# Attention values in two column groups, softmax sums apart, means from pair sums

## What was changed

- The value matmuls of the two heads write the two partition halves of oa; the weights are the 64 value columns alone.
- Sums go to ob by matmuls of their own (SM) against 64 columns of ones, one head to each half. Two neighbouring units are added first on VectorE (PA), and SM runs once for both, one group later; the last two units of a pair of heads are summed without an addition.
- Attention is issued in groups of two units: per group the values of two groups before, sums, then scores. NMA has two operations instead of three, NMV one instead of two.
- The mean of a layer norm takes sums of two tiles (one addition instead of two casts), so four matmuls instead of eight.
- Q projections stand on every second place, and what follows them starts four places later; the transposed values use a bank of sp instead of g; the second pair of logarithm and exponential of a layer norm (RSQ) is placed later.

```diff
+    groups = [(u, u + 1) for u in units if u % 2 == 0]
...
+        if AV_LAG <= i < len(groups) + AV_LAG:
+            due.append(groups[i - AV_LAG])
+        now = due if due and not (begins(due[0]) and i < free_from) else []
+        due = due[len(now):]
+        closing = any(ends_pair(u) for u, _ in now)
+        for group in now:
+            slot += [("AV", u) for u in group]
+        slot += [("SM", u) for u in added]
+        added = []
+        for group in now:
+            if closing:
+                slot += [("SM", u) for u in group]
+            else:
+                slot.append(("PA", group[0]))
+                added.append(group[0])
+        if closing:
+            tb, pc, _ = UNITS[now[-1][0]]
+            slot.append(("NMA", tb, pc))
+            scale.append((tb, pc))
+        if i < len(groups):
+            slot += [("AS", u) for u in groups[i]]
         slots.append(slot)
...
-            side.add(kv + 2 + 2 * (oc - oc // 3), ("Q", b, oc, 0), ("Q", b, oc, 1))
+            side.add(kv + 2 + 2 * (oc - QD[sb] * (oc // 3)), ("Q", b, oc, 0), ("Q", b, oc, 1))
...
-        begin = kv + 18.0 - base
+        begin = kv + (18.0 if QD[2] else 22.0) - base
...
-                    E.matmul(OA[:], ONED[:], two(XB, n), start=(dc == 0), stop=(dc == DC - 1))
+                    if dc % 2 == 1:
...
+                        E.matmul(OA[:], ONED[:], two(XB, n // 2), start=(dc == 1), stop=(dc == DC - 1))
...
-                    E.matmul(OA[:, o:512], VA[:, j * 128 + 64:j * 128 + 192], p_t(u, 0, o),
+                    v = VA[:, j * 128 + 64:j * 128 + 128]
+                    E.matmul(OA[0:64, o:512], v, p_t(u, 0, o),
                              start=(j == 0), stop=last, skip_group_check=True)
-                    E.matmul(OB[:, o:512], VA[:, j * 128:j * 128 + 128], p_t(u, 1, o),
+                    E.matmul(OA[64:128, o:512], v, p_t(u, 1, o),
                              start=(j == 0), stop=last, skip_group_check=True).then_inc(t_av, 1)
+                elif kind == "SM":
...
+                    if (u,) in PA_NO:
+                        E.wait_ge(v_pa, PA_NO[(u,)])
...
+                    E.matmul(OB[0:64, o:512], ONE[:, 0:64], p_t(u, 0, o),
+                             start=(j == 0), stop=last, skip_group_check=True)
+                    E.matmul(OB[64:128, o:512], ONE[:, 0:64], p_t(u, 1, o),
+                             start=(j == 0), stop=last, skip_group_check=True).then_inc(t_sm, 1)
...
+                elif kind == "PA":
...
+                    E.tensor_add(p_both(u, o, 512 - o), p_both(u, o, 512 - o),
+                                 p_both(u + 1, o, 512 - o)).then_inc(v_pa, 1)
...
-                    E.activation(T2[0:64, :], OA[64:128, :], AF.Ln).then_inc(a_nm, 1)
-                    E.activation(T2[64:128, :], OB[0:64, :], AF.Ln).then_inc(a_nm, 1)
+                    E.activation(T2[:], OB[:], AF.Ln).then_inc(a_nm, 1)
...
-                    E.tensor_copy(two(XB, n), x_t(ln, tb, dc)).then_inc(p_cs, 1)
+                    E.tensor_add(two(XB, n // 2), x_t(ln, tb, dc - 1), x_t(ln, tb, dc)).then_inc(p_cs, 1)
```

More of the change, by code:

```diff
@@ L31 @@
 AV_LAG = 2
+KV_AT = 12
+QD = (0, 0, 0)
+RSQ_AT = 4
 FIRST_LEAD = 12
@@ L34 @@
 WARM_UP = (8, 1, 20)
-TOGETHER = 2
-NM_LAG = 2
 def chunks_of(tb):
@@ L52, in first_col, with ends_pair, begins @@
     return max(0, j - 4 * tb) * 128
+def ends_pair(u):
+    tb, _, j = UNITS[u]
+    return j >= chunks_of(tb) - 2
+def begins(group):
+    return UNITS[group[0]][2] == 0
 def attention_slots(units):
+    groups = [(u, u + 1) for u in units if u % 2 == 0]
     slots = []
-    waiting = []
     scale = []
+    added = []
+    due = []
     free_from = 0
[L61 to L88, removed]
@@ new lines, in attention_slots @@
+    i = 0
+    while i < len(groups) + AV_LAG or due or scale:
+        slots.append([("NMV", *pair) for pair in scale])
+        if scale:
+            free_from = i + 1
+        scale = []
+        slot = []
+        if AV_LAG <= i < len(groups) + AV_LAG:
[6 more added lines that the diff above has]
+        slot += [("SM", u) for u in added]
+        added = []
+        for group in now:
[10 more added lines that the diff above has]
+            slot += [("AS", u) for u in groups[i]]
@@ L89, in attention_slots @@
         slots.append(slot)
+        i += 1
     return slots
@@ L226, in tile_order @@
         if sb == 0:
-            kv = base + 13
+            kv = base + KV_AT
             side.add(base + 3, ("CS", 1, b, 7), ("FIN", 1, b))
             side.add(base + 5, ("RST", 1, b))
+            side.add(base + 5 + RSQ_AT, ("RSQ", b))
             for dc in range(DC):
@@ L232, in tile_order @@
         else:
-            kv = wo_at + 45
+            kv = wo_at + 44
             for dc in range(DC):
@@ L239, in tile_order @@
             side.add(wo_at + 35, ("RST", 1, b))
+            side.add(wo_at + 35 + RSQ_AT, ("RSQ", b))
             for dc in range(DC):
@@ L242, in tile_order @@
         if sb == 0:
-            side.add(base + 6, ("GW", 0, 0), ("GW", 0, 1))
+            side.add(base + 6, ("GW", 0, 0))
+            side.add(base + 15, ("GW", 0, 1))
         side.add(kv, ("KV", b))
         for oc in range(8):
-            side.add(kv + 2 + 2 * (oc - oc // 3), ("Q", b, oc, 0), ("Q", b, oc, 1))
+            side.add(kv + 2 + 2 * (oc - QD[sb] * (oc // 3)), ("Q", b, oc, 0), ("Q", b, oc, 1))
             if oc >= 2:
-                side.add(kv + 2 + 2 * (oc - oc // 3), ("GQ", b, oc - 2))
+                side.add(kv + 2 + 2 * (oc - QD[sb] * (oc // 3)), ("GQ", b, oc - 2))
         side.add(kv + 4, ("GK", b), ("VT", b))
-        side.add(kv + 16, ("GQ", b, 6), ("GQ", b, 7), ("GR", b))
-        side.add(kv + 19, ("GF", b), ("GN", b))
+        side.add(kv + (16 if QD[sb] else 20), ("GQ", b, 6), ("GQ", b, 7), ("GR", b))
+        side.add(kv + (19 if QD[sb] else 23), ("GF", b), ("GN", b))
         fin = kv + 16 if sb == 0 else base + 14
@@ L256, in tile_order @@
         side.add(fin + 3, ("RST", 1, b + 1))
+        side.add(fin + 3 + RSQ_AT, ("RSQ", b + 1))
         for dc in range(DC):
@@ L263, in tile_order @@
         for oc in range(8):
-            side.add(kv + 2 + 2 * (oc - oc // 3), ("Q", b + 1, oc, 0), ("Q", b + 1, oc, 1))
+            side.add(kv + 2 + 2 * (oc - QD[2] * (oc // 3)), ("Q", b + 1, oc, 0), ("Q", b + 1, oc, 1))
             if oc >= 2:
-                side.add(kv + 2 + 2 * (oc - oc // 3), ("GQ", b + 1, oc - 2))
+                side.add(kv + 2 + 2 * (oc - QD[2] * (oc // 3)), ("GQ", b + 1, oc - 2))
         side.add(kv + 4, ("GK", b + 1), ("VT", b + 1))
-        side.add(kv + 14, ("GQ", b + 1, 6), ("GQ", b + 1, 7), ("GR", b + 1))
-        side.add(kv + 17, ("GF", b + 1), ("GN", b + 1))
-        begin = kv + 18.0 - base
+        side.add(kv + (14 if QD[2] else 18), ("GQ", b + 1, 6), ("GQ", b + 1, 7), ("GR", b + 1))
+        side.add(kv + (17 if QD[2] else 21), ("GF", b + 1), ("GN", b + 1))
+        begin = kv + (18.0 if QD[2] else 22.0) - base
         at = base + begin
@@ L382 @@
 SHIFT = {
-    "ACT": {"CS": -3, "GQ": -2, "GN": 4},
+    "ACT": {"CS": -3, "GQ": -2, "GN": 4, "NMA": 0.8},
     "DVE": {"CS": -3, "FIN": 1},
@@ L427, with sum_of @@
 NM_NO = numbered("NMA")
+SM_NO = numbered("SM")
+PA_NO = numbered("PA")
+def sum_of(u):
+    return SM_NO[(u,)] if (u,) in SM_NO else SM_NO[(u - 1,)]
 SX_NO = {k: n - 1 for k, n in numbered("SXL").items()}
@@ L434 @@
 CAST_BY_VECTOR = ((0, 0), (0, 1))
-CS_V = numbered("CS", only=lambda s: s[1:3] in CAST_BY_VECTOR)
-CS_P = numbered("CS", only=lambda s: s[1:3] not in CAST_BY_VECTOR)
+CS_V = numbered("CS", only=lambda s: s[3] % 2 == 1 and s[1:3] in CAST_BY_VECTOR)
+CS_P = numbered("CS", only=lambda s: s[3] % 2 == 1 and s[1:3] not in CAST_BY_VECTOR)
 def tile_of(step):
@@ L446, in tile_of @@
         return (kind,) + step[1:3], step[3] == 0, step[3] == 1
-    if kind in ("KV", "VT"):
+    if kind == "KV":
         return (kind, step[1]), True, True
@@ L668, in build_program @@
         t_av = sem("t_av")
+        v_pa = sem("v_pa")
+        t_sm = sem("t_sm")
         a_nm = sem("a_nm")
@@ L682, in free_of @@
                 return v_kv, 2 * (at[0] + 1)
-            if kind == "VT":
-                return v_vt, at[0] + 1
             if kind == "Q":
@@ L747, in tensor_program @@
                         if steps_before(step, "NMV"):
[L748 to L752, removed]
-                    E.matmul(OA[:], ONED[:], two(XB, n), start=(dc == 0), stop=(dc == DC - 1))
+                            E.wait_ge(v_nm, steps_before(step, "NMV"))
+                    if dc % 2 == 1:
+                        if (ln, tb) in CAST_BY_VECTOR:
+                            E.wait_ge(v_cs, CS_V[step[1:]])
+                        else:
+                            E.wait_ge(p_cs, CS_P[step[1:]])
+                        E.matmul(OA[:], ONED[:], two(XB, n // 2), start=(dc == 1), stop=(dc == DC - 1))
                     E.wait_ge(a_cs, n)
@@ L817, in tensor_program @@
                     E.wait_ge(v_kv, 2 * (tb + 1))
```

(87 more changed lines are left out.)

## The computation

```python
# per core: x is 2048 x 1024, float32
x = x + 0.5 * ffn(layernorm(x))
x = x + attn(layernorm(x))          # attn normalises its input once more
x = x + 0.5 * ffn(layernorm(x))

def ffn(x):                         # W_fc 4096x1024, W_proj 1024x4096
    y = square(relu(x @ W_fc.T)) @ W_proj.T
    # 5 steps of a spiking neuron driven by y; returns the mean of the spikes

def attn(x):                        # 16 heads of 64, one key and value head for all
    q = layer_norm(x) @ Wq ; k, v = split(x @ Wkv)
    p = softmax(causal(q @ k.T / 8))
    return (p @ v) @ Wo
```

## Where the time went without the edit

| | |
|---|---|
| median of 3 runs | 1399.84 us (1399.66 to 1497.44) |
| profiled execution | 1394.17 us, span of its slowest core 1392.6 us |
| cores | 1381.5 to 1392.6 us, granted clock 0.987 to 0.994 |
| PE (TensorE matmul) busy | 1297.9 us, 93% |
| DVE (VectorE) busy | 629.5 us, 45% |
| ACT (ScalarE) busy | 585.0 us, 42% |
| POOL (GpSimd) busy | 194.4 us, 14% |
| chain of waits | PE 78%, ACT 6%, issue 6%, DVE 5%, DMA 3% |

### One profiled run, no edit

One profiled execution on the slowest core, in us unless ns is written; L12 is line 12 of the kernel. 1 busy time (PEld: TensorE's weight loads), 2 busy tenths in 40 slices (PEclk: granted clock), 3 DMA queues, 4 the chain that ended last, 5 costly groups with the idle time before them and its releaser, 6 DMA issues.

```text
span 1392.6 us, 20595 instructions; the slowest of 8 cores (1381.5 to 1392.6 us)
## 1 busy us (share of the span) xinstructions
PE 1297.9 (93%) x6203; PEld 549.5 (39%) x6203; DVE 629.5 (45%) x1040; ACT 585.0 (42%) x829; POOL 194.4 (14%) x256
## 2 busy tenths in 40 slices
PE   6999999899988899889889999999999999999997
PEld 2444444333333333334334334333333333444443
DVE  4422577744222245447664323345356211357246
ACT  3433211123366655613132656556455777411300
POOL 1000221202122112214020001010021011110000
PEclk8999999999999999999999999999999999999999
DMA  8589595532642564576634111132444232377454
GB/s 181 92 169 234 118 211 149 128 123 63 121 122 32 150 219 119 169 223 200 200 114 154 61 31 61 61 109 80 134 138 132 76 91 80 118 220 217 153 177 125
DMA packets 96183, 186.51 MB, mean 134 GB/s; under 512 B 5456, under 2 KB 5840, under 8 KB 96080
## 3 DMA queue, kind: packets, MB, share of 16 engines
q1 hardware_dynamic: 83072, 159.67, 37.2%
q0 software_dynamic: 13008, 25.53, 11.6%
HBM read 166.40 MB, written 44.04 MB: 151 GB/s over the span
## 4 chain that ended last, share of the span: by engine, by line
PE 78%; ACT 6%; issue 6%; DVE 5%; DMA 3%; DVEq 1%; SPq 1%; ACTq 0%; POOL 0%; POOLq 0%
PE g L784 28%; PE g L771 26%; PE oa L882 5%; PE sp L864 4%; PE ob L884 4%; PE g L810 4%; PE g L894 3%; ACT PT L1146 3%; PE oa L753 1%; PE ob L755 1%; ACT H L1107 1%; DMA AO<-xin 1%; DMA WR<-wp 1%; ACT T L1156 1%; ACT T L1155 1%
## 5 line engine op out<-in xcount | busy, mean ns | idle before, releaser
L771 PE MATMUL g<-XN,WR 128*128 128x512 bf16 x2048 | 478.0, 383 | 13.4 <-ACT H L1107 6.3
L784 PE MATMUL g<-H,WR 128*128 128x512 bf16 x2048 | 475.6, 380 | 5.5 <-DMA WR<-wp 3.8
L1146 ACT ACTIVATE PT<-sp,NCB 128x1024 bf16<-128x1024 f32 (+1 forms) x320 | 296.8, 983 | 152.6 <-PE sp L866 152.3
L771 PEld LDWEIGHTS g<-XN,WR 128*128 128x128 bf16 x2048 | 196.9, 99 | 258.3 <-issue 41.5
L784 PEld LDWEIGHTS g<-H,WR 128*128 128x128 bf16 x2048 | 196.8, 98 | 246.0 <-issue 20.1
L956 DVE TENSOR_TENSOR H<-H 128x512 bf16<-128x512 bf16 x256 | 114.5, 449 | 358.1 <-ACT H L1107 354.8
L1107 ACT ACTIVATE H<-g 128x512 bf16<-128x512 f32 x224 | 133.2, 596 | 291.6 <-PE g L771 291.5
L1284 POOL TENSOR_TENSOR PT<-PT,CST 128x256 bf16<-128x256 bf16 x128 | 89.9, 713 | 584.8 <-ACT PT L1146 581.6
L882 PE MATMUL oa<-PT,VA 128*128 128x512 bf16 (+1 forms) x320 | 110.4, 350 | 23.7 <-ACT PT L1146 9.2
L961 DVE TENSOR_TENSOR Y<-g,R 128x512 f32<-128x512 f32 x64 | 44.2, 691 | 162.3 <-PE g L784 162.2
L884 PE MATMUL ob<-PT,VA 128*128 128x512 bf16 (+1 forms) x320 | 108.2, 349 | 0.0
(11 more groups left out here) (95 smaller groups left out, 810.7 us busy)
## 6 DMA issues: line engine op xcount, KB each, us to landing
WR<-wp SPq DMA_DIRECT2D x40, 1024.0 KB, 6.9
WR<-fc SPq DMA_DIRECT2D x28, 1024.0 KB, 5.9
WR<-wfc POOLq DMA_DIRECT2D x11, 1024.0 KB, 12.1
fc<-WR SPq DMA_DIRECT2D x8, 1024.0 KB, 14.5
WR<-wpj POOLq DMA_DIRECT2D x8, 1024.0 KB, 14.4
wp<-WR SPq DMA_DIRECT2D x8, 1024.0 KB, 10.6
x2d<-LNX SPq DMA_DIRECT2D x32, 256.0 KB, 6.2
LNX<-x1d SPq DMA_DIRECT2D x32, 256.0 KB, 7.2
```

The costliest lines, as they stand in the source:

```text
L771: mm = E.matmul(bank[:], w_tile(n, fc_col(fc, dc)), xn_t(tb, dc), start=(dc == 0), stop=(dc == DC - 1))
L784: mm = E.matmul(bank[:], w_tile(n, fc * 128), h_t(tb, fc), start=(fc == 0), stop=(fc == FCN - 1))
L1146: E.activation(p_both(u, o, 512 - o), s_both(u, o), AF.Exp, bias=NCB[:, tb * 8 + pc:tb * 8 + pc + 1]).then_inc(a_ex, 1)
```

## Expected

The prediction took TensorE to bound the kernel: about 19 us less work, and waits giving back about 8 us net of 5 us for additions. It predicted 1377 us, between 1355 and 1405.

## Timing with the edit

New time over old: 0.9548, so faster.

| | before | after |
|---|---|---|
| median (4 runs each) | 1400.07 us | 1338.02 us |
| ratio after/before | | 0.9548, 95% interval 0.9495 to 0.9600 |
| profiled execution, span of slowest core | 1394.17, 1392.6 us | 1334.12, 1332.6 us |
| TensorE busy on that core | 1297.9 us | 1272.6 us |
| TensorE idle on that core (span less busy) | 94.7 us | 60.0 us |

The kernel is 4.5% faster, 62 us between the medians. The 60 us between the two profiled spans split into 25 us less TensorE work and 35 us less TensorE idle time. (The highest times of either kernel, 1497 and 1401 us, are executions in which one die ran at a lower clock; the ratio leaves them out.)

The account below looks back on a forecast made before the run.

Parts of the forecast that it names:

- TensorE bounds the kernel, so work taken from it counts: Whole kernel: TensorE is busy for 93% of the span, so its time taken out counts, less new waits.
- Column groups run together: Value matmuls of two heads: two column groups were expected to run together, as score matmuls on separate row groups do.
- 57 us less for values: Value matmuls in attention: 544 x 0.21 = 114 us was to fall to 57.
- 32 us more for sums: New sum matmuls after adding neighbours: 192 pairs worth 152 full widths, 32 us added on TensorE.
- 16 us more for layout changes: TensorE's array layout in attention: each of 160 groups has one change more, 16 us added.
- 10 us less for means: Layer norm means: half of the 96 matmuls go, 10 us less on TensorE.
- the first three terms: TensorE work in attention: values from 114 to 57 us, sums 32 us added, layout changes 16 us added.
- The additions take 0.75 us and cost about 5 us where a sum comes early: VectorE's 128 additions of neighbours: 0.75 us each, some 95 us, mostly off the path; 5 us allowed.
- Waits give back about 8 us: TensorE's waits, with projections spread further: about 8 us given back, net of 5 us allowed for additions.
- the prediction's two reasons: 7.1 us wait for AO, mostly to go: normalisation loses one of three operations; values trail scores by twice as many places.
- The scores' wait for exponentials, 16.8 us, stays or grows: Score matmuls in attention: their 16.8 us wait stays or grows, as TensorE asks for exponentials sooner.
- Projections further apart help a little: Projections spread further: counted within the about 8 us that waits give back, with no size of its own.

## Looking back

### Why the prediction was wrong: the idle time, not the work, was mis-sized

The main cause of the 62 us is the handover between pairs of heads, where the banks that collect values and sums pass to the next pair. TensorE stood idle there for 41 us, and for 5 us after the change, with 5.5 us of a new wait for added neighbours beside it: 31 of the 60 us between the profiled spans, the largest part. Two things that took this away are each shown by a run: with only the distances between reciprocals, scaling and the next first value matmul set as in the changed kernel, the kernel before went from 1396.4 to 1373.8 us (ratio 0.9848), and the wait of first value matmuls from 23.6 to 1.3 us; and with the handover in the changed kernel made as long as before (two logarithms and two multiplications on half the partitions instead of one each) the ratio went from 0.9548 to 0.9736, 26 us back, and the wait of first value matmuls from 4.6 to 19.7 us. A third, that ScalarE now does the reciprocals behind the exponentials which the next scores need, was not run alone.

Point by point:

- **TensorE bounds the kernel, so work taken from it counts: right in the main.** Busy 93% before, 95% after, but new waits can take the gain back, as the next point shows.
- **Column groups run together; 57 us less for values, 32 us more for sums, 16 us more for layout changes, 10 us less for means, 19 us less in all: about right.** Two value matmuls start 0.01 us apart; TensorE is busy for 25 us less. The trace shows 134 layout changes more (462 places against 328 where matmuls of different layout follow one another), near 0.1 us each, so 13 us and not 16; there are 199 pairs of sums, not 192. In two variants of the changed kernel with equally long handovers, column groups and separate sums took 10 us less TensorE work than one wide matmul for values and sums, near the 9 us of the first three terms, but gained no time: a ratio of 0.9736 against 0.9734, equal to within about 5 us. So the column groups paid mainly through the shorter handover that they allow, not through the work.
- **The additions take 0.75 us and cost about 5 us where a sum comes early: right.** 720 ns for 1,024 elements, and 5.5 us of waits; there are 121 of them, not 128.
- **Waits give back about 8 us: this is the step that failed.** TensorE's idle time fell by 35 us. The prediction took one row, the wait of 7.1 us for the scaled output, as all that the handover costs. The same value matmuls waited another 9.2 us that the profile puts down to exponentials, 4.0 us that it puts down to the mask and 3.3 us with no releaser named; all were at the first chunk of a pair. That the exponentials were not the reason is shown by doubling the lag of values behind scores alone in the kernel before, which left these waits at 21.8 us and the time at a ratio of 1.0027. So one of the prediction's two reasons, that values trail the scores by twice as many places, is also wrong; the other, one operation less in ScalarE's part of the handover, points the right way, as the 26 us above show.
- **The scores' wait for exponentials, 16.8 us, stays or grows: wrong.** It fell to 0.2 us. With the handover's two distances moved alone in the kernel before, it stayed at 17.1 us; in two runs with the changed kernel's order but the handover as long as before, 1.2 and 1.5 us of it are left and the first values wait 20 us instead. This fits one handover felt at two places: in the kernel before, ScalarE does the reciprocals ahead of the exponentials that the scores need, in the changed kernel behind them. Which part of the new order frees the scores is not shown.
- **Projections further apart help a little: right in direction; it was given no size of its own.** Put back, with the query scaling and the norm's second logarithm and exponential, they cost 15 us (uncertain by about 8), with 6.3 us of TensorE's waits for relu and 9.2 us for query scaling and key/value work at the projections, most of which are gone in the changed kernel.
- **The mean's 10 us: open.** With eight casts and eight matmuls put back alone, TensorE worked 13 us more and the time rose by 6 us, which the uncertainty does not tell from 0 or 10.
- **The sum:** 19 us of work and 8 us of waits, the 5 us for additions already taken off, give 1373 us; the 1377 us predicted is 4 us more than its terms, which explains nothing of the miss.

The pieces, 21 us of places, 26 us of chain, 15 us of projections and 6 us of means, add up to 68 us for a measured 62 us; they were taken out of different kernels and need not add up. Left open, as not tried: what the order on ScalarE (exponentials ahead of reciprocals) and on TensorE (values ahead of scores within a group) are each worth in the changed kernel.

### What to carry to other kernels

When a few accumulators pass from one tile to the next, add up all waits of the first instruction that writes them, whatever releaser is named, and look at where in the loop they stand; a chain on two other engines between the last read and the next write can be shortened by filling all partitions in one operation, or given more places in the schedule. Test which wait is real by moving one distance at a time: two numbers of the schedule were worth 21 us here, and the lag that looked like the cause was worth nothing. When a wait disappears, look also at where it went: in the changed kernel with the handover made as long as before, the scores' wait was gone and 20 us of the values' wait stood in its place. Less work on the busiest engine is only worth what the new waits leave of it.

### What the runs showed of the hardware

Two matmuls of 128 rows by 64 columns, on different column groups and into different partition halves of one bank, start 3 ns apart in the median of 519 pairs, and at most 30 ns; a full-width pair takes a step of 0.21 to 0.24 us. The Trainium skill, "TensorE: Matmul & The Clock Gate", Part 3, gives about 4 ns between the starts of tiles that run together; the trace agrees in the median. Each change between the full array, row groups and column groups adds 0.09 to 0.10 us to the step, in either direction. An addition of 1,024 bf16 elements a partition took 720 ns on VectorE where one operation on 512 took about 450 ns, so one instruction over both heads takes a fifth less time than two.
